# Score bias by a TensorE identity matmul, and maxima applied by block-diagonal 32-row matmuls, in a decoder layer

### What is the reference?

```python
# self-attention; Q, K, V have 16 heads of 16
scores = jnp.einsum('bhqd,bhkd->bhqk', Q, K) / jnp.sqrt(16.0)
scores = scores + jax.nn.sigmoid(et_gate) * tp + is_gate     # tp: time_bias by k - q, same for all heads
attn = jax.nn.softmax(scores, axis=-1)
x = layernorm(x + (attn @ V) @ Wo.T + bo)
# cross-attention to ctx_1024: the same without a bias
x = layernorm(x + xattn(x, ctx_1024))
# FFN: fp4(silu(fp4(x) @ fp4(w_gate).T) * (fp4(x) @ fp4(w_up).T)) @ fp4(w_down).T
x = layernorm(x + ffn(x))
```

### Which lines change?

The bias of the first pass is no longer written by ScalarE: `bias_qk` becomes a 128 x 512 FP16 table (the bias of one head four times), and TensorE adds it to each bank by a matmul with an identity, which also opens the accumulation. This is queued on TensorE right before the first-pass scores, and waits for the exponential that read the banks of that pair in the tile before. The maxima are written as BF16 with a stride of 129 into a zeroed buffer of 516 columns, so that four BF16 transposes of 128 x 128 leave, for each group of 32 rows, a block-diagonal 32 x 512 matrix. ScalarE copies all 512 columns of it, and one matmul with 32 rows of minus ones and 512 columns subtracts the maxima in a bank, in place of four 128-row matmuls of 128 columns. The maxima, the shift copy and the shift matmuls are shared by both stages; the bias is of the self-attention stage alone.

```diff
-        bias_qk = sb("bias_qk", [P, P])
+        bias_qk = sb("bias_qk", [P, PER_BANK, P], F16)
-        a.mx = sb("mx", [P, GROUPS, ROWS])
-        a.mt = sb("mt", [P, P], BF16)
+        a.mx = sb("mx", [P, PER_BANK * (P + 1)], BF16)
+        a.mt = sb("mt", [P, PER_BANK * P], BF16)
...
             def shifted(t, pair):
+                for g in (2 * pair, 2 * pair + 1):
+                    r = slice(ROWS * g, ROWS * (g + 1))
+                    ins = pe.matmul(scores[:, g, :], minus[r, :], t.mt[r, :], start=False, stop=True,
+                                    skip_group_check=True)
+                return ins
+
+            def turn_maxima(to):
                 for idx in range(PER_BANK):
-                    for g in (2 * pair, 2 * pair + 1):
-                        ins = pe.matmul(scores[:, g, idx * P:(idx + 1) * P], negsel[:, g * PER_BANK + idx, :],
-                                        t.mt[:, :], start=False, stop=True, skip_group_check=True)
+                    ins = pe.transpose(to.bitcast(BF16)[:, idx * P:(idx + 1) * P], a.mx[:, idx * P:(idx + 1) * P],
+                                       ident_bf[:, :])
                 return ins
...
                 def first_scores(pair):
-                    pe.wait_ge(s["bias_a" + str(pair)], i + 1)
+                    at_least(pe, "exp_a" + str(pair), i)
+                    for g in (2 * pair, 2 * pair + 1):
+                        pe.matmul(scores[:, g, :], ident16[:, :], bias_qk[:, :, :].rearrange("p h n -> p (h n)"),
+                                  start=True, stop=False, skip_group_check=True)
                     pass_one(a.q[:, side], a.k[:, side], pair, True).then_inc(s["max_ps_a" + str(pair)], 1)
...
-                    turn(bank[1], flat(a.mx[:, :, :]), 1).then_inc(s["mt_ps_a"], 1)
+                    turn_maxima(bank[1]).then_inc(s["mt_ps_a"], 1)
...
-                    turn(bank[1], flat(a.mx[:, :, :]), 1).then_inc(s["mt_ps_b"], 1)
+                    turn_maxima(bank[1]).then_inc(s["mt_ps_b"], 1)
...
             def copy_shift(t, n, tile, src):
-                act.activation(t.mt[:, :], src[:, 0:P], ACT.Copy).then_inc(s["mt_" + n], 1)
+                act.activation(t.mt[:, :], src.bitcast(BF16)[:, 0:PER_BANK * P], ACT.Copy).then_inc(s["mt_" + n], 1)
...
-            def bias(pair, i):
-
-                at_least(act, "exp_a" + str(pair), i)
-                spread_bias(pair, bias_qk).then_inc(s["bias_a" + str(pair)], 1)
...
             act.wait_ge(s["bias_done"], 1)
-            act.wait_ge(s["banks_set"], 1)
-            bias(0, 0)
-            heads_a(0)
-            bias(1, 0)
-            high_of_x(1)
...
                     exponentials(a, "a", 0, i)
-                    if i + 1 < TILES:
-                        bias(0, i + 1)
                     exponentials(a, "a", 1, i)
                 if i + 2 < TILES:
                     act.wait_ge(s["v_ps_a"], i + 1)
                     high_of_x(i + 2)
-                if i + 1 < TILES:
-                    bias(1, i + 1)
...
-                dve.tensor_reduce(t.mx[:, 2 * pair:2 * pair + 2, 0:PER_BANK],
+                at = t.mx.rearrange("p (i c) -> p i c", c=P + 1)[:, :, 0:P].rearrange("p i (g r) -> p g i r", r=ROWS)
+                dve.tensor_reduce(at[:, 2 * pair:2 * pair + 2, :, 0],
```

More of the change, by code:

```diff
@@ L58 @@
 SEMS = (
-    "first_in small_in banks_set wqk_in wvo_in wcross_in gate_in up_in down_in init_done negsel_done sig_tanh bias_done w_high w_split "
+    "first_in small_in wqk_in wvo_in wcross_in gate_in up_in down_in init_done sig_tanh bias_done w_high w_split "
     "wq_rounded wq_scaled wt_filled wt_high wt_split "
     "xt_in0 xt_in1 xt_in2 xt_in3 xt_high_a xt_split_a qk_a k_a kq_low_a v_ps_a v_a max_ps_a0 max_ps_a1 max_a0 max_a1 seed_a0 seed_a1 "
-    "bias_a0 bias_a1 mt_ps_a mt_a score_a0 score_a1 exp_a0 exp_a1 pv_a ct_a tok_a ctxn_a ctx_out0 ctx_out1 "
+    "mt_ps_a mt_a score_a0 score_a1 exp_a0 exp_a1 pv_a ct_a tok_a ctxn_a ctx_out0 ctx_out1 "
     "x_in0 x_in1 att_in0 att_in1 cn_ps_o cn_o wo_o xb_o stat_o rstd_o shift_o x1 x1_high x1_split xt_ps_b xt_b "
@@ L104, in build @@
         qk_scale = sb("qk_scale", [P, 2])
-        negsel = sb("negsel", [P, H, P], BF16)
+        ident_bf = sb("ident_bf", [P, P], BF16)
+        minus = sb("minus", [P, P], BF16)
         qk_mid = sb("qk_mid", [P, 2 * D])
@@ L380, in _ @@
                 for idx in range(PER_BANK):
-                    ins = pe.matmul(scores[:, g, idx * P:(idx + 1) * P], ones[:, :], ones[:, :],
+                    pe.matmul(scores[:, g, idx * P:(idx + 1) * P], ones[:, :], ones[:, :],
                                     start=(idx == 0), stop=True, skip_group_check=True)
-            ins.then_inc(s["banks_set"], 1)
             pe.wait_ge(s["first_in"], 16)
@@ L389, in _ @@
             pe.wait_ge(s["bias_done"], 1)
-            pe.wait_ge(s["negsel_done"], 1)
             for i in range(TILES + 1):
@@ L628, in _ @@
             high_weights(wself16, wself, 2, 1)
+            heads_a(0)
+            high_of_x(1)
             act.wait_ge(s["bias_done"], 1)
-            act.wait_ge(s["banks_set"], 1)
-            bias(0, 0)
-            heads_a(0)
-            bias(1, 0)
-            high_of_x(1)
             for i in range(TILES + 1):
@@ L786, in _ @@
             pool.memset(eps[:, :], EPS)
-            pool.memset(a.mx[:, :, :], 0.0)
+            pool.memset(minus[:, :], -1.0)
+            pool.memset(a.mx[:, :], 0.0)
             pool.memset(a.v[:, :, :, HD + 1:ROWS], 0.0)
@@ L792, in _ @@
             low_of_x(0)
[L794 to L799, removed]
             low_of_x(1)
@@ L966, in _ @@
             link(dve.scalar_tensor_tensor(qk_bias[:, :], qk_bias[:, :], gates[:, 2:3], qk_mid[:, :], ALU.mult, ALU.add))
+            dve.tensor_scalar(qk_scale[:, :], parity, 1.0 / W_SCALE, None, ALU.mult)
             low_weights(wself16, wself, 0, 2, 1)
-            dve.tensor_scalar(qk_scale[:, :], parity, 1.0 / W_SCALE, None, ALU.mult)
             dve.tensor_copy(ident16[:, :], ident)
+            dve.tensor_copy(ident_bf[:, :], ident)
             dve.wait_ge(s["small_in"], 16)
@@ L973, in _ @@
             link(dve.tensor_scalar(bfull[:, :], bias_in, sig[:, 1:2], gates[:, 1:2], ALU.mult, ALU.add))
-            dve.tensor_scalar(bias_qk[:, :], bfull[:, 0:P], 4.0, None, ALU.mult)
+            dve.tensor_scalar(bias_qk[:, :, :], bfull[:, 0:P].unsqueeze(1).broadcast_to([P, PER_BANK, P]), 4.0, None,
+                              ALU.mult)
             dve.tensor_scalar(bias_kq[:, :], bfull[:, P:2 * P], 4.0, None, ALU.mult).then_inc(s["bias_done"], 1)
```

### What does the profiler show before the change?

How to read it: one execution, slowest core, us unless ns; L and a number is a source line. 1 busy time by engine, 2 the same in 40 slices (tenths; PEclk the granted TensorE clock), 3 DMA queues, 4 the chain that set the end, 5 groups by cost and what they waited for, 6 DMA issues and landing times.

```text
span 528.2 us, 17749 instructions; the slowest of 8 cores (518.9 to 528.2 us)
## 1 busy us (share of the span) xinstructions
PE 432.5 (82%) x6052; PEld 326.3 (62%) x6052; DVE 419.5 (79%) x1025; ACT 311.9 (59%) x579; POOL 215.2 (41%) x351
## 2 busy tenths in 40 slices
PE   2788888888878978888888879879889887987875
PEld 2667667676757866665666556566566565655543
DVE  3778778888644234689999999999999999999793
ACT  2597898889968655445554644555555465454231
POOL 2231231312111343325546645645655664563341
PEclk9798999999989979799999999999999999988989
DMA  7920111100351210000001001101101100000000
GB/s 207 306 82 11 13 23 13 23 12 13 45 148 12 52 31 22 22 2 22 3 31 33 12 21 33 32 2 31 32 2 32 32 12 3 12 12 1 12 11 22
DMA packets 42328, 19.04 MB, mean 36 GB/s; under 512 B 34048, under 2 KB 40192, under 8 KB 42112
## 3 DMA queue, kind: packets, MB, share of 16 engines
q1 hardware_dynamic: 42240, 17.90, 13.6%
HBM read 13.70 MB, written 4.19 MB: 34 GB/s over the span
## 4 chain that ended last, share of the span: by engine, by line
issue 26%; DVE 24%; PE 20%; ACT 17%; POOL 8%; DMA 2%; DVEq 1%; ACTq 1%; POOLq 0%; SPq 0%
ACT scores L599 5%; DVE mx L943 5%; ACT e L574 5%; PE work L280 4%; PE scores L294 4%; PE work L340 2%; DMA small_sb<-small 2%; POOL hq L837 2%; DVE q L920 2%; POOL tg L835 2%; POOL xq L874 2%; ACT q L564 2%; PE work L294 2%; DVE hh L1087 1%; POOL rstd_f L814 1%
## 5 line engine op out<-in xcount | busy, mean ns | idle before, releaser
L943 DVE TENSOR_REDUCE mx<-scores 128x8 f32<-128x1024 f32 x64 | 77.3, 1211 | 19.5 <-PE scores L307 19.5
L574 ACT ACTIVATE e<-scores 128x1024 f32<-128x1024 f32 x64 | 64.8, 1021 | 5.0 <-PE scores L324 5.0
L294 PE MATMUL scores<-wgu,xqt 128*128 128x352 f16 x384 | 65.2, 322 | 1.6 <-ACT xqt L724 1.6
L294 PEld LDWEIGHTS scores<-wgu,xqt 128*128 128x128 f16 x384 | 38.3, 100 | 22.6 <-issue 2.5
L746 ACT ACTIVATE hqt<-work 128x768 f16<-128x768 f16 x32 | 24.2, 808 | 32.3 <-PE work L346 32.3
L463 PE MATMUL work<-wdn,hqt 128*128 128x256 f16 x288 | 36.8, 276 | 7.8 <-ACT hqt L746 7.8
L805 POOL TENSOR_TENSOR wnorm<-wnorm,wmagic 128x384 f32<-128x384 f32 x12 | 12.0, 998 | 74.6 <-DVE wnorm L1012 74.6
L324 PE MATMUL scores<-mt,negsel 128*128 128x128 bf16 x512 | 40.7, 224 | 1.7 <-ACT mt L581 1.7
L334 PE MATMUL work<-e,v 128*32 128x128 f32 x1024 | 39.6, 281 | 1.6 <-ACT e L574 0.7
L581 ACT ACTIVATE mt<-work 128x128 bf16<-128x128 f32 x32 | 8.9, 277 | 51.6 <-PE work L340 51.6
L324 PEld LDWEIGHTS scores<-mt,negsel 128*128 128x128 bf16 x512 | 29.9, 99 | 9.6 <-issue 4.7
(11 more groups left out here) (154 smaller groups left out, 1123.0 us busy)
## 6 DMA issues: line engine op xcount, KB each, us to landing
wraw<-w_ffn SPq DMA_DIRECT2D x3, 768.0 KB, 15.3
xt_a<-xt SPq DMA_DIRECT2D x4, 512.0 KB, 15.9
x_o<-x SPq DMA_DIRECT2D x16, 128.0 KB, 2.2
ctx_dram<-ctx SPq DMA_DIRECT2D x16, 128.0 KB, 3.0
wraw<-ctxt SPq DMA_DIRECT2D x4, 512.0 KB, 8.9
att<-ctx_dram SPq DMA_DIRECT2D x16, 128.0 KB, 2.2
out<-y_sb SPq DMA_DIRECT2D x16, 128.0 KB, 1.7
wself<-w_self SPq DMA_DIRECT2D x2, 512.0 KB, 8.6
```

The lines of the kernel that those rows point to most:

```text
L294: ins = pe.matmul(to[:, 0:width], lhs[:, x_part, c, :], w(w_part, c), start=(c == 0 and n == 0), stop=(c == KC - 1 and n == len(PARTS) - 1))
L574: act.activation(t.e[:, 2 * pair:2 * pair + 2, :, :].rearrange("p g h n -> p (g h n)"), scores[:, 2 * pair:2 * pair + 2, :].rearrange("p g ...
L943: dve.tensor_reduce(t.mx[:, 2 * pair:2 * pair + 2, 0:PER_BANK], scores[:, 2 * pair:2 * pair + 2, :].rearrange("p g (h k) -> p g h k", k=P) ...
```

### What were the times without the change?

| | |
|---|---|
| Time, median of 3 runs | 529.25 us (528.22 to 538.66) |
| Profiled execution: its time and its span | 528.22 us; 528.2 us |
| Busy, share of the span | TensorE 82%, VectorE 79%, ScalarE 59%, GpSimd 41% |
| Bias copies of the first pass, ScalarE L599 | 32 of 1024 ns, 32.8 us |
| Bias copies of the second pass, ScalarE L599 | 32 of 1024 ns, 32.8 us |
| Shift matmuls, TensorE L324, 128 columns each | 512, 40.7 us busy |
| Shift copies, ScalarE L581, 128 x 128 | 32 of 277 ns, 8.9 us |
| Maxima, VectorE L943 | 64 of 1211 ns, 77.3 us |
| 20 to 110 us (self-attention) | ScalarE busy 74.64 us, VectorE 70.32 us, TensorE 77.61 us |
| 300 to 400 us (second stage) | VectorE busy 96.42 us, ScalarE 52.31 us, TensorE 84.70 us |

### Faster or slower?

The edit cost 0.71% of the run time.

The changed kernel takes 532.09 us (median of 4 runs, 530.24 to 532.85); the kernel before took 528.74 us beside it. The ratio is 1.0071, 95% interval 1.0047 to 1.0096: 0.7% slower.

What follows compares the result with a forecast made beforehand. The loop ending each self-attention tile was taken as the bound: VectorE and TensorE with weight rounding, ScalarE's queue without. Tiles 3 to 11 level, some 3, 2 and 1 us saved elsewhere, later stage unchanged: -6 us, 523 us, range 514 to 530.

Steps and rivals of the forecast that it cites:

- The bias off ScalarE: First stage: saves some 3 us over tiles 12 to 14, 2 us over tiles 0 to 2, 1 us at the start.
- Tiles 3 to 11 stay near 9.3 us: First stage, tiles with weight rounding: 0.46 us of VectorE idling removed, 0.47 us of bias matmuls added before the first scores.
- The shorter shift matmuls are no change: Second stage: shift matmuls get shorter, but they are not on VectorE, which is 96% busy, so no change.
- The longer shift copy, off VectorE, is no change: Second stage: shift copy longer by some 0.3 us, not on VectorE, which is 96% busy, so no change.
- The slower case that the prediction named: Self-attention stage: both bias matmul pairs in series in all fifteen periods, 0.94 us against 0.46 regained; adds 7 us, giving 536.

### Why was the prediction wrong?

The forecast was 523 us, 6 us faster, from four terms: tiles with weight rounding level, tiles without it and the start shorter, the second stage unchanged. The kernel took 532.09 us, 0.7% slower than before and above the range of 514 to 530. **The main cause is the shift by 32-row matmuls in overlapping pairs: with it TensorE's clock fell to half again and again. With the same shift done over all 128 rows, and everything else of the change kept, the kernel took 524.54 us, 7.6 us less, and faster than before (ratio 0.9917, 0.9889 to 0.9944).** The new way of applying the maxima was taken as costing nothing; that step failed.

- *The bias off ScalarE: a gain of about 6 us.* The total came out, in part by luck. With the bias moved and nothing else the kernel took 522.1 us (ratio 0.9882, 0.9812 to 0.9951); its start is 1.2 us shorter (1 was forecast), tiles 0 to 2 of the first stage 3.1 us (2) and tiles 12 to 14, which have no weight rounding, 3.4 us (3). But for tiles 12 to 14 the forecast was about 1 us a tile from a shorter ScalarE queue, and tiles without a disturbance went there from 9.35 to 9.45 us down to 8.81, about 0.6 each. The rest is tile 13, which took 11.46 to 13.04 us on five cores of the kernel before, with half-clock spells, and 8.81 to 9.91 with the bias moved. The forecast had no term for that.
- *Tiles 3 to 11 stay near 9.3 us, as two bias matmuls of 0.47 us cancel a wait of 0.46 us.* The mechanism was seen: the wait ahead of the first maxima went from 0.76 to 1.19 us, and the later one vanished. But the median tile came out at 9.55 us (9.44 before), also with the bias alone, and those nine tiles lose 1.9 us by it (84.8 to 86.7). The sum counted one loop and left out the second pair's bias matmuls: the second maxima of a tile now wait 0.19 us for TensorE, where they did not wait before.
- *The shorter shift matmuls are no change.* This is the step that failed most: they were put at nothing in the second stage, left out of the sum in the first, and TensorE's clock was in no term and no rival. The two matmuls of a pair overlap and take 0.38 us instead of 0.62. Over the whole run the mean clock of the cores lay between 0.963 and 0.998 before and lies between 0.939 and 0.951 now. In tiles 3 to 11 of the first stage it was 1.00 on all cores before, with the bias alone moved, with the shift copy alone widened, and with everything changed but the shift done over 128 rows; with the 32-row shift it was 0.93 to 0.98, and 19 of 72 tiles took over 11 us instead of 9.55. With 128-row matmuls none of them did, and those nine tiles were 4.3 us shorter.
- *What lets the clock fall stays open.* The 32-row shift leaves TensorE idle for longer behind the second shift (1.26 us where it was 0.40, at the start of the second stage), and half clock follows there. But idle time alone does not sort the kernels: in the first three tiles of the second stage the longest idle time was 1.85 us before, on cores at clock 1.00, and 1.32 us in the changed kernel, at 0.81 to 0.87.
- *The longer shift copy, off VectorE, is no change in a stage where VectorE is 96% busy.* This failed too, at a smaller price. VectorE has the same instructions there, but eight of its steady tiles (those behind its first three) keep it busy for 147.38 us instead of 145.71, and take 152.94 us instead of 151.40. Widening the copy alone, in the kernel before, gave 147.12 and 152.80 us, at full clock. The copy delays GpSimd's work, which then falls on other VectorE instructions: one of them went from 534 to 702 ns at the mean with unchanged operands, as it started during a GpSimd instruction 14 times in 16 instead of 8. It took 0.33 us when no GpSimd instruction was running at its start and 0.74 to 0.78 us when one was. Moving GpSimd's work alone was not tried.
- *Where the clock cost and where not.* It cost time in tiles 3 to 11 of the first stage and in the first three tiles of the second (49.0 us before, 53.1 after). With filler matmuls behind each shift of the second stage, one core ran those three tiles at full clock in 49.5 us and another, in the same execution, at 0.84 in 54.0. In the steady tiles behind them (3 to 14 of that stage) it cost nothing: with the filler the clock there was 1.00 on all cores instead of 0.94 to 0.96, and tiles still took 19.0 us. The filler left the kernel as slow as the changed one (533.03 us).

In steps the kernel took 522.1 us with the bias alone, 524.54 with the wide copy and its transposes beside it and the shift over 128 rows, and 532.09 with the 32-row shift.

Left open: the 4.1 us lost in the first three tiles of the second stage are not all the 32-row shift's. With 128 rows those tiles still took 51.7 us and with the wide copy alone 51.3, at clocks down to 0.87 and 0.84, so more than half of that loss comes with the wider copy; the parts were not separated further. Nor was it tried whether fewer rows or the shorter time of the shift matters to the clock.

The slower case that the prediction named, both pairs of bias matmuls in series for 7 us, did not come true: nine tiles lost 1.9 us by the bias.

### What carries over to other kernels?

A matmul made shorter is not free: compare the granted clock behind it with that of the kernel before, tile by tile and on every core, since a fall to half speed is paid by whatever TensorE does next if that is on the path to the end of a tile (11.08 us for a tile with such a spell, 9.55 without). In a stage bound by VectorE, a longer instruction on another engine can still cost time by moving GpSimd's work against VectorE's (eight tiles 1.4 us longer by a wider ScalarE copy alone); compare the mean duration of unchanged VectorE instructions. When a change has several parts, time them singly: here moving the bias won 1.2% and the new way of applying the maxima lost more than that. And a stretch that gets shorter by the forecast amount may do so for another reason: look at single tiles, as tile 13 here.

### What had not been expected of the hardware

- 32-row matmuls of 512 columns on two row groups took 0.38 to 0.39 us for the pair, 128-row ones 0.59 to 0.61 us, and the kernel with the slower pair was 7.6 us faster. The Trainium skill, "TensorE: Matmul & The Clock Gate", Part 3, says that matmuls on different row groups run at the same time; the pair's 0.38 us agrees.
- Cores of one execution differ: with filler matmuls behind the shifts of the second stage, one core ran the first three tiles of the second stage at clock 1.00, in 49.5 us, and seven at 0.84 to 0.87, in 53.4 to 54.8. With the shift over 128 rows it was 49.5 us on two cores at 0.97 and 1.00 and 51.1 to 52.2 on six at 0.87 to 0.93.
